# Gate weights of an eight-core attention layer: half of the next block dequantised and turned during the present gate, with four places for turned weights

## The edit

There are four places `wg_r` for turned weights, the fourth in memory that attention used before. VectorE dequantises parts 0 and 1 of block `oc + 1` before the bias additions of block `oc`, and parts 2 and 3 after them. SyncE issues the turns of parts 0 and 1 of a block, then (after the bias additions of the block before) the bias load for the next block, then the turns of parts 2 and 3, and then the scales for the block two ahead, without a wait of their own.

```diff
@@ -237,7 +237,8 @@
         scz = [at(f"scz{k}", [128, 128], F32, R0 + 1312 + 512 * k) for k in range(2)]
         bias_bc = [at(f"bias_bc{k}", [128, 256], F32, R0 + 3360 + KB * k) for k in range(2)]
         xnT = at("xnT", [128, 32 * NT], BF16, R5)
-        wg_r = [at(f"wg_r{k}", [128, 2048], BF16, (R4, R4 + 4 * KB, R5 + 64 * KB)[k]) for k in range(3)]
+        wg_r = [at(f"wg_r{k}", [128, 2048], BF16, (R4, R4 + 4 * KB, R5 + 64 * KB, R5 + 84 * KB)[k])
+                for k in range(4)]
         x_t = [at(f"x_t{k}", [128, 512], F32, R5 + 68 * KB + 2 * KB * k) for k in range(4)]
         gb_t = [at(f"gb_t{k}", [128, 512], F32, R5 + 76 * KB + 2 * KB * k) for k in range(2)]
         s_keep = at("s_keep", [128, 4 * 512], BF16, R5 + 80 * KB)
@@ -315,7 +316,7 @@
         sz_ld = [sem(f"sz_ld{k}") for k in range(2)]
         b_ld = [sem(f"b_ld{k}") for k in range(2)]
         w_deq = sem("w_deq")
-        wT_ld = [sem(f"wT_ld{k}") for k in range(3)]
+        wT_ld = [sem(f"wT_ld{k}") for k in range(4)]
         sp_mm = sem("sp_mm")
         sp_cp = sem("sp_cp")
         gp_mm = sem("gp_mm")
@@ -1012,7 +1013,7 @@
                     b = 4 * oc + kc
                     if oc == 0:
                         pe.wait_ge(xr_ld[kc], 16)
-                    pe.wait_ge(wT_ld[b % 3], 32 * (b // 3 + 1))
+                    pe.wait_ge(wT_ld[b % 4], 32 * (b // 4 + 1))
                     for rt in range(8):
                         if kc == 0 and rt % 2 == 0 and oc >= 1:
                             pe.wait_ge(gb_add, 4 * (oc - 1) + rt // 2 + 1)
@@ -1020,7 +1021,7 @@
                             K = 8 * kc + k
                             mm = pe.matmul(bank(4 + rt // 2)[:, (rt % 2) * 256:(rt % 2) * 256 + 256],
                                            xnT[:, K * NT + rt * 128:K * NT + rt * 128 + 128],
-                                           wg_r[b % 3][:, k * 256:k * 256 + 256],
+                                           wg_r[b % 4][:, k * 256:k * 256 + 256],
                                            start=(K == 0 and rt % 2 == 0), stop=(K == 31),
                                            skip_group_check=True)
                         if kc == 3 and rt % 2 == 1:
@@ -1076,7 +1077,7 @@
                     ve.wait_ge(sz_ld[oc % 2], 16 * (oc // 2 + 1))
                 ve.wait_ge(qs_ld[b % 2], 16 * (b // 2 + 1))
                 if b >= 2:
-                    ve.wait_ge(wT_ld[(b - 2) % 3], 32 * ((b - 2) // 3 + 1))
+                    ve.wait_ge(wT_ld[(b - 2) % 4], 32 * ((b - 2) // 4 + 1))
                 for ot in range(2):
                     for k in range(8):
                         col = ot * 32 + kc * 8 + k
@@ -1124,6 +1125,10 @@
             dequantise(2)
             dequantise(3)
             for oc in range(16):
+
+                if oc < 15:
+                    dequantise(4 * (oc + 1))
+                    dequantise(4 * (oc + 1) + 1)
                 for b in range(4):
                     i = 4 * oc + b
                     add_bias(i)
@@ -1131,8 +1136,8 @@
                         finish_rows(i - 1)
                 finish_rows(4 * oc + 3)
                 if oc < 15:
-                    for kc in range(4):
-                        dequantise(4 * (oc + 1) + kc)
+                    dequantise(4 * (oc + 1) + 2)
+                    dequantise(4 * (oc + 1) + 3)
 
         @blk.sync
         def _(sp):
@@ -1141,22 +1146,25 @@
                 if b + 2 < 64:
                     sp.dma_start(out=q_st[b % 2][:].rearrange("p (t n) -> p t n", t=2),
                                  in_=q_t[(b + 2) // 4, (b + 2) % 4]).then_inc(qs_ld[b % 2], 16)
-                if b >= 3:
-                    sp.wait_ge(wg_used, b - 2)
+                if b >= 4:
+                    sp.wait_ge(wg_used, b - 3)
                 for ot in range(2):
                     sp.dma_start_transpose(
-                        out=wg_r[b % 3][:].rearrange("p (k n) -> p k n", k=8)[:, :, ot * 128:ot * 128 + 128],
-                        in_=w_nat[b % 2][:, ot * 1024:ot * 1024 + 1024]).then_inc(wT_ld[b % 3], 16)
+                        out=wg_r[b % 4][:].rearrange("p (k n) -> p k n", k=8)[:, :, ot * 128:ot * 128 + 128],
+                        in_=w_nat[b % 2][:, ot * 1024:ot * 1024 + 1024]).then_inc(wT_ld[b % 4], 16)
 
             for oc in range(16):
-                for kc in range(4):
-                    turn_weights(4 * oc + kc)
+                turn_weights(4 * oc)
+                turn_weights(4 * oc + 1)
+                if 1 <= oc < 15:
+                    sp.wait_ge(gb_add, 4 * oc)
+                    sp.dma_start(out=bias_bc[(oc + 1) % 2][:],
+                                 in_=bias_t[oc + 1:oc + 2, :].to_broadcast([128, 256])
+                                 ).then_inc(b_ld[(oc + 1) % 2], 16)
+                turn_weights(4 * oc + 2)
+                turn_weights(4 * oc + 3)
                 if oc + 2 < 16:
-                    sp.wait_ge(gb_add, 4 * (oc + 1))
                     sp.dma_start(out=scz[oc % 2][:], in_=scz_t[oc + 2]).then_inc(sz_ld[oc % 2], 16)
-                    sp.dma_start(out=bias_bc[oc % 2][:],
-                                 in_=bias_t[oc + 2:oc + 3, :].to_broadcast([128, 256])
-                                 ).then_inc(b_ld[oc % 2], 16)
 
     return nc
 
```

## What the kernel has to compute

```python
def ffn(x, qweight, scales, scaled_zeros, bias):      # O = 4096, G = 32, GS = 128
    w = qweight.astype(jnp.float32) * scales + scaled_zeros   # (O, G, GS)
    w = w.reshape(O, I)                                        # I = 4096
    return jnp.einsum('bsi,oi->bso', x, w) + bias

xn = _layernorm(x, axis=-1)
s = attn(xn, ...)          # ends in  out @ w_out
g = _silu(ffn(xn, qweight, scales, scaled_zeros, bias))
x = x + s * g              # x: (4, 2048, 4096)
```

## The kernel as it stood

| | us |
|---|---|
| measured times, two runs | 2383.65 and 2610.79 (median 2497.22) |
| profiled execution, its own time | 2385.75 |
| span of its slowest core (core 4) | 2384.2 |
| spans of the eight cores | 2331.0 to 2384.2 |
| TensorE busy over the span | 2136.0 (90%) |
| VectorE busy over the span | 1081.7 (45%) |
| idle time of TensorE just before gate matmuls, ended by a turn `wg_r<-w_nat` | 91.1 |

### Profiler output for the unedited kernel

One profiled execution on the slowest core, in us unless ns is written; L12 is line 12 of the kernel. 1 busy time (PEld: TensorE's weight loads), 2 busy tenths in 40 slices (PEclk: granted clock), 3 DMA queues, 4 the chain that ended last, 5 costly groups with the idle time before them and its releaser, 6 DMA issues.

```text
span 2384.2 us, 48671 instructions; the slowest of 8 cores (2331.0 to 2384.2 us)
## 1 busy us (share of the span) xinstructions
PE 2136.0 (90%) x18897; PEld 1571.0 (66%) x19040; DVE 1081.7 (45%) x2272; ACT 699.1 (29%) x1099; POOL 69.2 (3%) x135
## 2 busy tenths in 40 slices
PE   2889999999999998999998679889789989899898
PEld 1555445666666665665665568777678778787777
DVE  3763000656666665665665234333334344444334
ACT  1554001555555554555554100000000000000000
POOL 0000000000000000000000000000000000000000
PEclk9999999999999999999999789999899999999999
DMA  9769550788888888788877978899988888889995
GB/s 228 228 187 213 106 89 5 116 131 133 136 134 128 129 128 114 130 133 118 136 127 126 250 162 186 169 159 167 150 151 173 147 177 188 160 185 168 162 173 107
DMA packets 564273, 358.06 MB, mean 150 GB/s; under 512 B 497104, under 2 KB 534352, under 8 KB 549072
## 3 DMA queue, kind: packets, MB, share of 16 engines
q1 hardware_dynamic: 510656, 243.25, 53.3%
q0 software_dynamic: 18576, 78.13, 22.3%
q10 hardware_dynamic: 34816, 33.56, 4.8%
HBM read 286.17 MB, written 25.17 MB: 131 GB/s over the span
## 4 chain that ended last, share of the span: by engine, by line
PE 59%; DMA 18%; SPq 8%; DVE 8%; issue 5%; ACT 1%; DVEq 0%; ACTq 0%
PE ps_all L1021 14%; DMA wg_r<-w_nat 10%; PE ps_all L578 7%; SPq L1147 7%; PE ps_all L632 6%; PE ps_all L1000 5%; PE ps_all L708 5%; DMA PT<-P 5%; PE ps_all L695 4%; PE ps_all L641 4%; PE ps_all L664 4%; PE ps_all L652 4%; PE ps_kv L542 3%; PE ps_all L694 3%; DVE w_nat L1084 2%
## 5 line engine op out<-in xcount | busy, mean ns | idle before, releaser
L1021 PE MATMUL ps_all<-wg_r,xnT 128*128 128x256 bf16 x4096 | 476.5, 281 | 97.0 <-DMA wg_r<-w_nat 91.1
L1021 PEld LDWEIGHTS ps_all<-wg_r,xnT 128*128 128x128 bf16 x4096 | 410.6, 101 | 162.9 <-issue 104.6
L1000 PE MATMUL ps_all<-wo_r,oT 128*128 128x256 bf16 x4032 | 444.7, 273 | 12.8 <-PE ps_all L1021 7.3
L1000 PEld LDWEIGHTS ps_all<-wo_r,oT 128*128 128x128 bf16 x4032 | 394.2, 98 | 63.1 <-issue 16.8
L1084 DVE TENSOR_SCALAR w_nat<-q_st,scz 128x128 bf16<-128x128 int32 x1024 | 266.7, 342 | 371.0 <-DMA wg_r<-w_nat 371.0
L813 DVE TENSOR_REDUCE negm<-ps_all 128x1 f32<-128x2048 f32 (+7 forms) x256 | 347.7, 1358 | 88.6 <-PE ps_all L695 71.7
L881 ACT ACTIVATE P<-ps_all,negm 128x2048 bf16<-128x2048 f32 (+7 forms) x256 | 313.1, 1223 | 242.2 <-DVE negm L813 242.2
L695 PE MATMUL ps_all<-krT,qr 128*128 128x512 bf16 (+1 forms) x640 | 227.1, 363 | 5.1 <-issue 0.2
L694 PE MATMUL ps_all<-kn,qn 128*128 128x512 bf16 (+1 forms) x546 | 196.3, 359 | 17.6 <-ACT P L881 17.3
L708 PEld LDWEIGHTS ps_all<-v,PT 128*128 128x128 bf16 x2304 | 152.8, 99 | 87.4 <-issue 45.6
L708 PE MATMUL ps_all<-v,PT 128*128 128x128 bf16 x2304 | 174.4, 222 | 37.7 <-DMA PT<-P 34.3
(11 more groups left out here) (70 smaller groups left out, 1632.3 us busy)
## 6 DMA issues: line engine op xcount, KB each, us to landing
q_st<-q_t SPq DMA_DIRECT2D x64, 1024.0 KB, 8.8
xa<-x_ln SPq DMA_DIRECT2D x32, 1024.0 KB, 7.7
wo_r<-wout_t POOLq DMA_DIRECT2D x64, 512.0 KB, 11.3
wh<-wh_t POOLq DMA_DIRECT2D x32, 640.0 KB, 8.7
x_t<-x_ln ACTq DMA_DIRECT2D x64, 256.0 KB, 4.3
out_own<-x_t ACTq DMA_DIRECT2D x64, 256.0 KB, 2.9
wqd_bf<-wqd_t POOLq DMA_DIRECT2D x12, 1024.0 KB, 10.7
xnT<-xn_scr SPq DMA_DIRECT2D x4, 2048.0 KB, 9.8
```

The lines of the kernel that those rows point to most:

```text
L1000: mm = pe.matmul(bank(rt // 2)[:, (rt % 2) * 256:(rt % 2) * 256 + 256], oT[:, K * NT + rt * 128:K * NT + rt * 128 + 128], wo_r[b % 4][:, k ...
L1021: mm = pe.matmul(bank(4 + rt // 2)[:, (rt % 2) * 256:(rt % 2) * 256 + 256], xnT[:, K * NT + rt * 128:K * NT + rt * 128 + 128], wg_r[b % 3] ...
```

## Forecast, written ahead of the run

TensorE sets the last stage's time except while waiting for turned gate weights. From 2384 us, minus 100 us of waits and slower matmuls, plus 11 us left over: 2295 us, 8 in 10 between 2278 and 2345.

## Timing with the edit

New time over old: 0.9622, so faster.

| | us |
|---|---|
| changed kernel, median of 11 runs | 2306.79 (2289.28 to 2632.25) |
| kernel before beside it, median of 10 runs | 2398.06 (2371.56 to 2621.98) |
| ratio | 0.9622, 95% interval 0.9569 to 0.9675 |
| profiled execution: span of the slowest core | 2384.2 before, 2292.9 after |

The lists here and in the experiments contain some runs of the chip's slower state, which the medians count and the ratios leave out. The change makes the kernel 3.8% faster.

A forecast was written before the change was run, and what follows sets the result against it.

The forecast's parts named there:

- The sum: Last stage from 1388 us: without waits 888.6 us, last matmul at 2276.7; waits cost 100 us, 11 kept, giving 2295 us.
- The 11 us: Last stage: allowance kept for leftover waits after the change, added in 2384 - 100 + 11 = 2295 us.
- a first gate: Start of the last stage's sum: first gate left as it is, at 30.42 us.
- A term read wrong: Split of the 100 us in the last stage: gate's own idle time about 90 us, slower matmuls most of the rest.
- The worst chain: Behind the gate: the pair left lands at about 28 and 52 us after its end, wanted at 43 and 50.
- The clock: Matmuls behind a wait: 192 take 22.9 us at a clock of 0.86, where 21.1 would do.
- when the early turns start: During the present gate: blocks 0 and 1 turned as their places come free, 21 and 14 us before its end.
- why the turns are late: Behind the gate: dequantisation starts only after its end; with two w_nat buffers VectorE waits 14.5 and 20.3 us for turns.
- The rival of the prediction: Last stage: turns bound by shared transfers, cycles stay near 62 us, 20 us won, 2364 us; chance of within 2% 0.10.
- The traffic: Whole last stage after the change: would need 181 GB/s; a cycle without waits moved 191 GB/s.
- the DMA share: Last stage: transfers are the danger at share 0.86, but a cycle without waits ran at 0.85.

## Review

### Why the prediction was right, and where it was not

**Main cause.** The change gains 3.8% because the two parts that are still turned behind the gate are wanted 14 us later than the two that were first before, and by then they have nearly always landed: behind the first gate TensorE waited over 0.8 us for a turn in 113 of 480 cases before (60 parts on eight cores) and in 3 of 480 after. In the kernel before, TensorE stood still up to 91.1 us for turned gate weights (on the slowest core 13.9 us of it ahead of the first gate) and ran some of its matmuls slower behind these waits. Turning the four parts of a block began only 9 us behind the gate's end, while the output projection ran, and there the loads of the projection's weights run beside the turns and stretch them. With those loads left out, and the order of everything else kept, the waits fell to 4.0 us on the slowest core, none of them behind the first gate, and the time to 0.9514 of before. The change leaves this contention as it is (a turn in the projection half takes 14.5 us before and 14.3 after) but puts only parts 2 and 3 into it, which TensorE wants 43 and 50 us behind the gate's end instead of 29 and 36 for the first two. Waits fell to 23.8 us, 19.6 of them ahead of the first gate, and the time to 0.9622 (0.9569 to 0.9675).

**The sum.** Forecast were 2295 us and a gain of 89 us: 100 us of waits and slowed matmuls, less 11 us left over. The profiled span fell by 91.3 us, 67.3 in idle time and 22.6 in faster matmuls. The forecast put the last matmul without any wait at 2276.7 us, which counts one step of 0.48 us too many; it ended at 2285.4, so 9.1 us were left over against 11. They are 2.9 us from a later first gate, 0.3 from its slower matmuls, and 5.9 from one wait of 4.29 us and the 64 matmuls behind it (8.59 us where 6.99 would do). The 11 us were kept back without a term behind them, and a third of what came in their place was a first gate that the forecast took as unchanged: that the two are so near is partly luck.

**A term read wrong.** The forecast split its 100 us into about 90 us of waits of the gate and 10 us of slower matmuls. The 90 us are the whole kernel's 91.1 and contain the 13.9 us ahead of the first gate, where its own sum starts only at that gate. Behind it the waits were 77.2 us, and slower matmuls cost about 24 us (476.5 us busy, where 30.42 + 15 x 28.11 = 452.1 would do). The total was taken from the end of the last matmul, so the forecast did not suffer.

**The worst chain.** The forecast said that the pair left behind the gate lands at about 28 and 52 us behind its end, as the first pair did at worst in the kernel before, with the two wanted at 43 and 50 us. The worst cycle of the slowest core was somewhat longer: the gate ended at 1707.6, part 2 landed 42.7 us later, hardly in time, and part 3 at 1762.1, 54 us later, which is the 4.29 us wait. The median over the eight cores is 28 us for part 2 and 42 for part 3.

**The clock.** The forecast counted the slower matmuls behind a wait as part of what is won, and that holds. It put the clock of the 192 matmuls behind the longest wait at 0.86; this is the mean of a stretch of 62 us that includes the wait, and over the matmuls alone it is 0.92:

```profile
1723.80:1746.70 22.90, 22.86 (x192) 19.57 (x192) 7.93 (x22) 1.36 (x3) 0.00 (x0) 0.92 0.67 115
```

What an idle TensorE loses is seen in two windows of the kernel before, one with TensorE idle and one just behind:

```profile
1712.00:1722.00 10.00, 0.00 (x0) 0.00 (x0) 0.00 (x0) 0.00 (x0) 0.00 (x0) 0.50 1.09 73
1722.00:1732.00 10.00, 8.18 (x60) 6.66 (x61) 4.19 (x16) 0.00 (x0) 0.00 (x0) 0.73 1.16 217
```

The granted clock is 0.50 in the idle window (1.2 of 2.4 GHz) and 0.73 on average in the next, where TensorE works again; over the stage the mean rose from 0.95 to 0.99. The Trainium skill, "TensorE: Matmul & The Clock Gate", section "What's actually happening", says that the throttled state is the default and that activity releases it; the trace agrees with its 0.50.

**A step that mostly missed: when the early turns start.** The prediction had parts 0 and 1 turned 21 and 14 us ahead of the gate's end, as their places come free. Over 15 blocks on eight cores that came true in 64 of 120 cases for part 0 and in 39 of 120 for part 1; the medians are 20.9 and 8.6 us. On the slowest core they were turned 10.7 to 20.9 and 3.2 to 13.9 us ahead. Elsewhere the place was free and something else was late: for part 0 mostly the queue of SyncE, which was still issuing the turn of part 3 of the block before, and for part 1 mostly the dequantisation, which waits until that turn has freed its buffer `w_nat`. None of this mattered, since both parts landed at least 26 us before TensorE wanted them. So the fourth place does nothing for the time: alone it gave 0.9981 (0.9927 to 1.0036), and the new order with three places gave 0.9583 (0.9545 to 0.9620).

**A step that was too simple: why the turns are late.** The prediction named the late start and the two buffers. (It also had the first two parts dequantised 5 us behind the gate's end; that is when dequantising begins, and they were ready 9 and 13 us behind it.) The start alone does not decide. With parts 0 and 1 dequantised ahead but turned about 3 us behind the gate's end, some 6 us sooner than in the kernel before, the kernel took 1.0531 (1.0454 to 1.0607) of its time, with up to 222.3 us of waits. Holding these turns until the row loads had landed brought it to 1.0338; the remaining loss is not explained. The sum survived since it used the landing times as measured, under the traffic that was to stay. By that run, it would have failed for a change that starts the turns earlier within the same half.

**What a turn meets.** In the kernel before, by queue, while a late turn was under way from 1702 to 1712 (packets, MB, share of 16 engines; q0 carries the `wo_r` loads, q1 `q_st` and the turns):

```profile
q1 hardware_dynamic: 1112, 0.31, 67.4%
q0 software_dynamic: 137, 0.49, 54.9%
```

and that window beside one 20 us earlier, while the output projection ran (us, busy us by engine, granted clock, DMA share, GB/s):

```profile
1682.00:1692.00 10.00, 10.00 (x94) 8.97 (x92) 2.75 (x11) 0.00 (x0) 0.53 (x1) 1.00 1.17 220
1702.00:1712.00 10.00, 5.77 (x53) 4.92 (x51) 1.46 (x6) 0.00 (x0) 0.00 (x0) 0.92 1.25 81
```

The packets of the first queue are small, 0.31 MB in 1112, and those of `wo_r` large, 0.49 MB in 137. The DMA engines show as fully busy in both windows (the share adds up the times of packets, and can exceed 1), but move 81 GB/s in one and 220 in the other. The Trainium skill, "DMA: Bandwidth & Descriptors", section "Queues, rings and completion order", says that each DMA engine takes turns between its queues packet by packet. By that, a queue of small packets would lose most beside one of large packets; the run without the `wo_r` loads agrees (7.2 us against 14.5), but no run here shows the taking of turns itself.

**The rival of the prediction**, that a turn inside the gate delays the load and the turn behind it so that cycles stay near 62 us, did not come: cycles are 57.2 us. The traffic was foreseen (181 GB/s needed, 180 measured), but not the DMA share, which rose to 0.97 on the slowest core where a cycle without waits had shown 0.85.

**How little is needed.** With one part ahead instead of two the kernel was at 0.9682 (0.9638 to 0.9726): one part moves the first deadline behind the gate from 29 to 36 us, and the waits on the slowest core fall from 91.1 to 33.8 us.

### What to carry to other kernels

When an engine waits for a transfer that is itself slow, ask which loads run beside it at that hour, and time the same transfer in another phase: here one turn took 14.5 us beside the projection's weight loads and 7.6 us in the gate half. Work taken out of the crowded phase helps by what stays in it, which is wanted later; work merely begun earlier within it may lose. Before giving a pipeline another buffer, see whether what it would start earlier is ever late: the fourth place served turns that had 26 us or more to spare.

### What was not expected of the hardware

- A turn's landing time depended on its surroundings by a factor of up to four for the same transfer: 7.2 us with the weight loads left out, 14.5 us beside them, 21.3 and 30.0 us in the two orders in which parts dequantised ahead were turned only behind the gate. What made those two slow is known in part only.
- In the new order with three places the turns of the gate half landed in 3.8 us, with four in 8.8 us. In the trace with three, the `q_st` load is issued and the turn waits some microseconds for its place, so the 1 MB load is well on its way when the turn is issued; with four both are often issued together. The changed kernel shows the same within itself: over its eight cores, a turn of part 0 issued 3 us or more behind its load took a median of 5.3 us (46 cases), and one issued right behind it 9.1 us (53 cases). The DMA share from 1390 to 2280 us was 0.88 with three places against 0.98 with four on the slowest cores, for the same traffic (181 and 180 GB/s). Over the eight cores, up to 2250 us, it was 0.80 to 0.93 against 0.89 to 1.03. So a high share is not by itself a sign of more traffic. That the order of load and turn is the cause is read from the traces and was not tried by itself.

```profile
1390.00:2280.00 890.00, 871.80 (x7917) 773.78 (x7918) 377.95 (x1175) 73.75 (x122) 29.61 (x56) 0.99 0.88 181
```

```profile
1390.00:2280.00 890.00, 870.17 (x7889) 771.71 (x7890) 378.12 (x1172) 72.96 (x120) 29.94 (x56) 0.99 0.98 180
```

The first row is the kernel with three places, the second the changed kernel.
